# The first two weight tiles of the last layer's gated network: one order of half-products against another

**Profile.** The page is one execution under the profiler, slowest core; times in us unless marked ns, Lnnn a source line. Parts: engine busy times, 40 slices in busy tenths (PEclk is TensorE's granted clock), DMA queues, the critical chain, the costliest instruction groups (busy, mean ns, idle before and its releaser), DMA issues.

```text
span 1198.1 us, 22841 instructions
## 1 busy us (share of the span) xinstructions
PE 1080.1 (90%) x7400; PEld 936.2 (78%) x7400; DVE 739.8 (62%) x2271; ACT 616.9 (51%) x1463; POOL 621.0 (52%) x720
## 2 busy tenths in 40 slices
PE   4678897786799999999999999999999978999995
PEld 3356675555689998989989999999989856888884
DVE  3778787757666666565566656565665775433446
ACT  3468776743556665656666565666666531111110
POOL 1589798854535344534544454453445424544444
PEclk9799999987899999999999999999999988999998
DMA  7111212021001011001101110010100100111101
GB/s 256 59 62 42 64 47 62 2 102 53 36 2 54 1 37 54 35 0 53 35 0 53 35 47 6 35 53 0 35 0 2 53 1 27 53 54 53 53 1 70
DMA packets 36920, 50.38 MB, mean 42 GB/s; under 512 B 4835, under 2 KB 26225, under 8 KB 35827
## 3 DMA queue, kind: packets, MB, share of 16 engines
q1 hardware_dynamic: 36240, 49.27, 12.2%
q10 hardware_dynamic: 614, 0.29, 0.1%
HBM read 44.10 MB, written 5.24 MB: 41 GB/s over the span
## 4 chain that ended last, share of the span: by engine, by line
PE 61%; DVE 8%; ACT 4%; issue 4%; POOL 1%; DVEq 0%; ACTq 0%; POOLq 0%
PE bank L177 20%; PE bank L178 19%; PE bank L179 19%; PE bank L1455 2%; ACT prob L1624 1%; DVE q_sum L1725 1%; DVE q_sum L1720 1%; ACT q_rot L1591 1%; ACT q_rot L1590 1%; DVE pT_lo L1756 1%; DVE turn_tok L1243 1%; DVE post_six L1225 1%; DVE XT_lo L1313 1%; DVE pre_six L1225 1%; DVE acc L1243 0%
## 5 line engine op out<-in xcount | busy, mean ns | idle before, releaser
L177 PE MATMUL bank<-XT_hi,w_hi 128*128 128x256 f32 x768 | 221.6, 288 | 3.8 <-DVE XT_lo L1313 3.8
L178 PE MATMUL bank<-XT_lo,w_hi 128*128 128x256 f32 x768 | 218.3, 284 | 0.0
L179 PE MATMUL bank<-XT_hi,w_lo 128*128 128x256 f32 x768 | 218.1, 284 | 0.0
L177 PEld LDWEIGHTS bank<-XT_hi,w_hi 128*128 128x128 f32 x768 | 147.1, 192 | 4.0 <-DVE XT_lo L1313 4.0
L1624 ACT ACTIVATE prob<-prob,neg_max 128x128 f32<-128x128 f32 (+1 forms) x256 | 113.3, 444 | 67.6 <-DVE neg_max L1744 67.6
L179 PEld LDWEIGHTS bank<-XT_hi,w_lo 128*128 128x128 f32 x768 | 146.7, 191 | 0.0
L178 PEld LDWEIGHTS bank<-XT_lo,w_hi 128*128 128x128 f32 x768 | 146.7, 191 | 0.0
L1901 POOL TENSOR_SCALAR prob<-prob,row_inv 128x128 f32<-128x128 f32 (+1 forms) x256 | 137.3, 554 | 4.9 <-DVE row_inv L1752 4.9
L1893 POOL TENSOR_TENSOR q_rot<-q_rot,sin 128x512 f32<-128x512 f32 x64 | 82.3, 1287 | 86.7 <-ACT q_rot L1591 86.7
L1889 POOL TENSOR_TENSOR k_rot<-k_rot,sin 128x256 f32<-128x256 f32 x32 | 23.6, 738 | 177.0 <-ACT k_rot L1591 177.0
L425 POOL TENSOR_TENSOR prob_lo<-prob,prob_hi 128x768 f16<-128x768 f32 x64 | 105.1, 1645 | 15.9 <-ACT prob_hi L576 15.9
(11 more groups left out here) (195 smaller groups left out, 3219.0 us busy)
## 6 DMA issues: line engine op xcount, KB each, us to landing
wo_raw<-in_wo_dram SPq DMA_DIRECT2D x9, 1024.0 KB, 4.8
ffn_raw<-in_ffn_w_dram SPq DMA_DIRECT2D x11, 768.0 KB, 4.3
w_raw<-in_w_dram SPq DMA_DIRECT2D x8, 1024.0 KB, 6.2
q_aug<-q_bounce SPq DMA_DIRECT2D x112, 64.0 KB, 2.1
w_raw<-in_w_dram SPq DMA_DIRECT2D x8, 512.0 KB, 4.2
q_bounce<-q_stage SPq DMA_DIRECT2D x16, 192.0 KB, 2.0
X<-in_x_dram SPq DMA_DIRECT2D x4, 512.0 KB, 9.1
out_dram<-X SPq DMA_DIRECT2D x8, 256.0 KB, 2.0
```

Source lines behind the costliest of these rows:

```text
L177: pe.matmul(out, lh, rh, start=first, stop=False)
L178: pe.matmul(out, lh, rl, start=False, stop=False)
L179: return pe.matmul(out, ll, rh, start=False, stop=last)
```

**Timings so far.**

| what | value |
|---|---|
| time, median of 3 runs | 1199.25 us (1197.17 to 1200.18) |
| time of the profiled execution, and its span | 1199.91 us, 1198.1 us |
| TensorE busy | 1080.1 us, 90% of the span |
| VectorE, ScalarE, GpSimd busy | 739.8, 616.9, 621.0 us |
| mean granted clock of TensorE | 0.961 |
| share of TensorE in the chain that ended last | 61% |
| TensorE busy from 995 to 1000 us, and from 1000 to 1005 us | 4.36 us, 1.77 us |
| TensorE busy from 1010 to 1040 us | 30.00 us |

**Computes.**

```python
def _L1_ffn_ref(x, W_gate, W_up, W_down):
    xt = x.reshape(-1, x.shape[-1])
    up = xt @ W_up.T
    gate = jax.nn.silu(xt @ W_gate.T)
    y = gate * up @ W_down.T
    return y.reshape(out_shape)
...
x = x + _layernorm(_L1_ffn_ref(_layernorm(x, axis=-1), L1_ffn_W_gate, L1_ffn_W_up, L1_ffn_W_down), axis=-1)
```

**Patch.** On TensorE, the first two weight tiles are taken together: gate and up of tile 0 and of tile 1 for the first half of the tokens, then the turns of the last four token tiles, then gate and up of both for the second half, then the down product of tile 0. The two PSUM pairs and the two slots of `act_gate` and `h32` are used by weight tile instead of by half in these four turns. ScalarE, VectorE and GpSimd follow the same order; the lines of `pool` outside `step` stay as they are. From tile 2 on the order is the one of before. The hunks for the wait counts of the down product (`h_lo` by `turn_of`) and of the split (`used`) are left out here.

```diff
--- before.py
+++ after.py
@@ -1988,6 +1988,20 @@
     def ends(f):
         return isinstance(f, int) and f == FT - 1
 
+    def turn_of(f, c):
+
+        return c * 2 + f if isinstance(f, int) and f < 2 else f * C + c
+
+    def slot_of(f, c):
+
+        return f if isinstance(f, int) and f < 2 else c
+
+    def turns(f):
+
+        if not isinstance(f, int) or f >= 2:
+            return [(f, 0), (f, 1)]
+        return [[(0, 0)], [(1, 0), (0, 1), (1, 1)]][f]
+
     def sync(sp):
         sp.wait_ge(*room)
         for f in range(2):
@@ -2000,23 +2014,34 @@
         sp.dma_start(raw[(FT - 1) % 2][:, :], dram["ffn_w"][FT - 1]).then_inc(raw_in[(FT - 1) % 2], 16)
 
     def tensor(pe):
+        def gate_up(f, n, c):
+            pair = slot_of(f, c)
+            for up, done in ((0, gate_done), (1, up_done)):
+                if past(turn_of(f, c), 2):
+                    pe.wait_ge(h_done, turn_of(f, c) - 1)
+                for k in range(KD):
+                    cols = slice(k * 2 * P + up * P, k * 2 * P + up * P + P)
+                    xs = slice(c * TC, (c + 1) * TC)
+                    last = split_product(pe, ps[2 * pair + up][:, :], (w[n][0][:, cols], w[n][1][:, cols]),
+                                         (XT[0][:, k, xs], XT[1][:, k, xs]), k == 0, k == KD - 1)
+                last.then_inc(done, 1)
+
         def step(f, n):
-            pe.wait_ge(gu_lo, f + 1)
-            for c in range(C):
-                if isinstance(f, int) and f == 0:
-                    if c == 1:
-                        for t in range(NT // C, NT):
-                            stream.turn(pe, 1, t, t)
-                    pe.wait_ge(stream.lo_out, NT + (c + 1) * (NT // C))
-                for up, done in ((0, gate_done), (1, up_done)):
-                    if past(f, 1):
-                        pe.wait_ge(h_done, (f - 1) * C + c + 1)
-                    for k in range(KD):
-                        cols = slice(k * 2 * P + up * P, k * 2 * P + up * P + P)
-                        xs = slice(c * TC, (c + 1) * TC)
-                        last = split_product(pe, ps[2 * c + up][:, :], (w[n][0][:, cols], w[n][1][:, cols]),
-                                             (XT[0][:, k, xs], XT[1][:, k, xs]), k == 0, k == KD - 1)
-                    last.then_inc(done, 1)
+            if isinstance(f, int) and f == 0:
+                pe.wait_ge(stream.lo_out, NT + NT // C)
+            if isinstance(f, int) and f < 2:
+                pe.wait_ge(gu_lo, f + 1)
+                gate_up(f, n, 0)
+            if isinstance(f, int) and f == 1:
+                for t in range(NT // C, NT):
+                    stream.turn(pe, 1, t, t)
+                pe.wait_ge(stream.lo_out, 2 * NT)
+                gate_up(0, 0, 1)
+                gate_up(1, 1, 1)
+            if past(f, 2):
+                pe.wait_ge(gu_lo, f + 1)
+                for c in range(C):
+                    gate_up(f, n, c)
             if past(f, 1) and not ends(f):
                 down((f - 1,), f - 1, 1 - n)
 
...
@@ -2040,33 +2065,58 @@
         down((FT - 2, FT - 1), FT - 2, (FT - 2) % 2)
 
     def scalar(act):
+        def gate(f, c):
+            number, slot = turn_of(f, c), slot_of(f, c)
+            act.wait_ge(gate_done, number + 1)
+            if past(number, 2):
+                act.wait_ge(h_done, number - 1)
+            act.activation(act_gate[:, slot, :], ps[2 * slot][:, :], ACT.Silu).then_inc(gate_out, 1)
+
+        def high(f, n, c):
+            act.wait_ge(h_done, turn_of(f, c) + 1)
+            act.activation(h[n][0][:, c, :], h32[:, slot_of(f, c), :], ACT.Copy).then_inc(h_hi, 1)
+
         def step(f, n):
-            for c in range(C):
-                act.wait_ge(gate_done, f * C + c + 1)
-                if past(f, 1):
-                    act.wait_ge(h_done, (f - 1) * C + c + 1)
-                act.activation(act_gate[:, c, :], ps[2 * c][:, :], ACT.Silu).then_inc(gate_out, 1)
-                if c == 0 and isinstance(f, int) and f == 0:
-                    for t in range(NT // C, NT):
-                        stream.hi(act, 1, t, t)
-            for c in range(C):
-
-                act.wait_ge(h_done, f * C + c + 1)
-                act.activation(h[n][0][:, c, :], h32[:, c, :], ACT.Copy).then_inc(h_hi, 1)
+            if isinstance(f, int) and f == 0:
+                gate(0, 0)
+                high(0, 0, 0)
+            elif isinstance(f, int) and f == 1:
+                gate(1, 0)
+                high(1, 1, 0)
+                for t in range(NT // C, NT):
+                    stream.hi(act, 1, t, t)
+                for m in range(2):
+                    gate(m, 1)
+                for m in range(2):
+                    high(m, m, 1)
+            else:
+                for c in range(C):
+                    gate(f, c)
+                for c in range(C):
+                    high(f, n, c)
 
         over_tiles(act, step)
 
     def vector(dve):
+        def gated(f, c):
+            number, slot = turn_of(f, c), slot_of(f, c)
+            dve.wait_ge(gate_out, number + 1)
+            dve.wait_ge(up_done, number + 1)
+            if past(number, 2):
+                dve.wait_ge(h_lo, number - 1)
+            dve.tensor_tensor(h32[:, slot, :], ps[2 * slot + 1][:, :], act_gate[:, slot, :], ALU.mult).then_inc(h_done, 1)
+
         def step(f, n):
-            for c in range(C):
-                dve.wait_ge(gate_out, f * C + c + 1)
-                dve.wait_ge(up_done, f * C + c + 1)
-                if past(f, 1):
-                    dve.wait_ge(h_lo, (f - 1) * C + c + 1)
-                dve.tensor_tensor(h32[:, c, :], ps[2 * c + 1][:, :], act_gate[:, c, :], ALU.mult).then_inc(h_done, 1)
-                if c == 0 and isinstance(f, int) and f == 0:
-                    for t in range(NT // C, NT):
-                        stream.lo(dve, 1, t, t)
+            if isinstance(f, int) and f < 2:
+                gated(f, 0)
+            if isinstance(f, int) and f == 1:
+                for t in range(NT // C, NT):
+                    stream.lo(dve, 1, t, t)
+                for m in range(2):
+                    gated(m, 1)
+            if past(f, 2):
+                for c in range(C):
+                    gated(f, c)
             if past(f, 1) and not ends(f):
                 add(f - 1)
 
...
@@ -2111,12 +2161,18 @@
         split_gate_up(pl, 0, 0)
 
     def pool(pl):
+        def low(f, n, c):
+            pl.wait_ge(h_hi, turn_of(f, c) + 1)
+            pl.tensor_tensor(h[n][1][:, c, :], h32[:, slot_of(f, c), :], h[n][0][:, c, :].bitcast(F32), ALU.subtract).then_inc(h_lo, 1)
+
         def step(f, n, ahead=True):
-            for c in range(C):
-                pl.wait_ge(h_hi, f * C + c + 1)
-                pl.tensor_tensor(h[n][1][:, c, :], h32[:, c, :], h[n][0][:, c, :].bitcast(F32), ALU.subtract).then_inc(h_lo, 1)
+            for m, c in turns(f):
+                low(m, m if isinstance(f, int) and f < 2 else n, c)
+            if isinstance(f, int) and f == 1:
+                split_gate_up(pl, 2, 0)
             if ahead:
                 split_down(pl, f + 1, 1 - n)
+            if ahead and past(f, 1):
                 split_gate_up(pl, f + 2, n)
 
         split_down(pl, 0, 0)
```

More of the change, by code:

```diff
@@ L2032, in down @@
                     if t % (NT // C) == 0:
-                        pe.wait_ge(h_lo, tile * C + c + 1)
+                        pe.wait_ge(h_lo, turn_of(tile, c) + 1)
                     m = (n + number) % 2
@@ L2096, in split @@
         if past(f, 2):
-            pl.wait_ge(used, (f - 1) * count)
+            pl.wait_ge(used, 3 if isinstance(f, int) and f == 2 and count == C else (f - 1) * count)
         stand_apart(pl)
```

**Outcome.** Change in run time: +0.65%.

The changed kernel took 1207.9 us (median of 6 runs, 1204.35 to 1211.61) against 1199.72 us for the kernel before in the same comparison. The ratio is 1.0065 with a 95% interval of 1.0040 to 1.0091, that is 4.8 to 10.9 us slower. The profiled execution took 1207.23 us, its span is 1205.4 us (before: 1199.91 and 1198.1).

What follows compares the result with a forecast made beforehand. TensorE, never resting from 1006.44 us until about 1180 us, was the bound, so delay at the layer's start is paid at the end. Losses of 5.1 + 1.0 + 0.9 = 7.0 us gave 1206.2 us, between 1203.6 and 1208.4.

Steps and rivals of the forecast that it cites:

- No start before 1006.7 us: TensorE at tile 1's first product: GpSimd splits its weights only by 1006.73 us, so no earlier start than before (1006.44).
- Turns and wait: Turns, copies and subtractions behind tile 1's half-product: second half starts about 1018.5 us instead of 1013.4, 5.1 us lost.
- The second fall of the clock: TensorE idles 2.5 us before the second half; another clock fall would cost up to 1.5 us, counted as 1.0.
- The first fall: Tile 1's first products run at clock near 0.55 again; VectorE takes its up product 7.32 us after start, as before.
- Tile 2's weights: GpSimd splits gate and up of tile 2 only after step 1's three low parts, about 0.9 us too late.
- The way to the other side: Tile 1's weights split by 998.4 us: half-product fills the hole, clock holds, about 1195 us; faster by over 0.3%: chance 0.03.

**Why the prediction was right, and which terms were mis-sized.**

The forecast was 1206.2 us, between 1203.6 and 1208.4, slower with a chance of 0.92. Measured were 1207.9 us (median of 6), 0.4 to 0.9% slower than before. Direction, mechanism and range held. Two terms, both of the clock, were too small, and that for tile 2's weights a little. By the one pair of traces alone the loss was 9.1 us instead of the forecast 7.0, and 1199.25 + 9.1 = 1208.35 us would have been at the very edge of the range; that the median came out nearer than that, 8.2 us above the one of the kernel before, is in part luck.

**The main cause.** In the new order TensorE reaches tile 1's first product at 996.70 us, but GpSimd, which splits each weight tile into a high and a low part, still does that tile behind the last scales of the layer before and behind the down weights of tile 0, and is ready at 1004.92 us. TensorE takes its products and turns in the order of the program, and the turns of the last four token tiles now stand behind this product: their tokens are ready at 1001.60 us, and they run at 1013.42 us. So the hole in which they used to run stays empty, and they come out of it onto the path. Two runs show that it takes both. With the split of tile 1 moved ahead, into GpSimd's idle time, and nothing else, the changed kernel took 1195.61 us instead of 1207.9, a ratio to the kernel before of 0.9985 instead of 1.0065. With the split left late and only the turns put back ahead of the product, together with their copies and subtractions on ScalarE and VectorE, it took 1200.15 us, a ratio of 1.0017.

**No start before 1006.7 us.** The prediction said that tile 1's product starts no earlier than the second half did before. In the traces it starts 3.46 us behind VectorE's first gated product of the layer, where the second half started 3.12 us behind it before. That held, and costs 0.34 us.

**Turns and wait, 5.1 us with that late start.** The prediction had the turns and the copies and subtractions of their results, which now lie behind tile 1's product, delay the second half of the tokens. Between the gated products of tile 1's first half and tile 0's second half lie 1025.47 - 1013.69 = 11.78 us in the change. With TensorE's idle time filled by products that nobody reads, which hold its clock up, it is 1020.50 - 1010.16 = 10.34 us, and with no turns and no wait between them 5.57 us (1019.33 - 1013.76 in the kernel before). So turns and wait are 10.34 - 5.57 = 4.77 us, with the late start 5.11. The term was right. These are the third and fourth gated products of the kernel before:

```profile
1019.33 0.69 DVE L2066 TENSOR_TENSOR h<-bank,act_gate 128x512 f32<-128x512 f32 x1 [4.88 <-PE bank L179]
1024.90 0.69 DVE L2066 TENSOR_TENSOR h<-bank,act_gate 128x512 f32<-128x512 f32 x1 [4.88 <-PE bank L179]
```

**The second fall of the clock, 1.0 us.** The prediction had TensorE's clock fall again while it waits behind the turns. This was taken as "up to 1.5" and discounted, as if it might not come. It came: the windows show the granted clock at 0.79 in 1015 to 1020 us, and it costs 11.78 - 10.34 = 1.44 us.

**The first fall, 0 us in the sum: the step that failed.** The prediction took the slow stretch behind TensorE's first rest to be as long as before: it said that "VectorE takes its up product 7.32 us after the start, as before". It took 8.71 us. After the 8.28 us of rest 14 products ran 0.43 us apart (1.2 GHz) before the clock rose, where before, with turns in the hole, 7 did. That is 1.39 us more. But the full rest is not needed for it: with the turns back in the hole and a last wait of 2.23 us, 14 products were slow as well. What sets 7 or 14 is open. The Trainium skill, in "TensorE: Matmul & The Clock Gate", Part 1: The HAM clock gate, says that the number of cold products differs from run to run of the same kernel, with 6, 11 and 14 as its examples. The counts here lie in that span, but two traces with the change's order both show 14 here and two traces with the old order both show 7. In the block before, where no edit touches TensorE's work, a wait of 1.93 to 1.95 us (at 985.61 us in the kernel before) left 7 or 8 slow products in all seven traces, so there the count hardly varied from run to run. That speaks for the order of the work as the cause of 7 or 14 and does not show it.

**Tile 2's weights, 0.9 us.** The prediction had GpSimd split tile 2's weights too late, because three low parts stand ahead of them; it gave the 0.9 us without a working. TensorE waited 0.88 us for them after tile 0's down product. With their split put ahead of the low parts of the second half on GpSimd, the wait was gone and the end came 1.16 us sooner. The mechanism was right and the size a little small: from the last product ahead of the wait to the first behind it lie 1037.33 - 1036.07 = 1.26 us, and to the next one 0.34, where dense products lie 0.23 us apart, which makes 1.14 us.

The sum over one pair of traces, from VectorE's first gated product to the end: 0.34 (late start) + 1.39 (longer slow stretch) + 4.77 (turns and wait) + 1.44 (second fall) + 1.14 (tile 2's weights: 174.34 - 173.20 us from the fourth gated product to the end) + 0.02 (from the third gated product to the fourth) = 9.10 us, which is 203.88 - 194.78. The prediction had 7.0. The difference of the medians, 8.2 us, lies between, and its interval of 4.8 to 10.9 us holds both.

**The way to the other side.** The prediction put the time at about 1195 us if tile 1's weights were ready in time. With their split moved ahead it was 1195.61 us. That the two are so close is in part luck: the kernel before took 1198.41 us in the same comparison and not the 1199.25 us that the prediction started from. The reason given, that the clock holds, was only half right: the clock held in the hole, but TensorE then waited 3.80 us for the turned tokens and 8 products ran slow (7 in the kernel before). And against the kernel before, the gain can't be told from none (0.9985, 0.9966 to 1.0004); in the traces it is 194.78 - 193.65 = 1.1 us. The same split moved in the kernel before changed nothing (194.78 us both times).

**What to carry to other kernels.**

Before work is pulled forward into a hole on one engine, look at when every input of it is ready on the others: the product moved here needed weights that GpSimd had ready 8.28 us too late. In an in-order queue, the worse damage is to what stands behind the early but unready instruction; here the turns, which were ready and fitted the hole, cost 4.8 us with the wait for their results once they stood behind it, and 1.4 us more for the fall of the clock that followed. Put the unready work last, or move what it waits for first (here neither beat the kernel before clear of noise: ratios 1.0017 and 0.9985), and price each new wait of TensorE with the slow products that can follow it: 7 to 14 after the waits of 1.87 us and more of this layer, none after those of 0.9 us.

**What the runs showed of the hardware.**

The slow stretch after a rest did not follow the length of the last wait. These two lines, from the timeline of TensorE in the kernel before, are the last slow product after the rest and the first at full clock:

```profile
1009.16 0.54 PE L177 MATMUL bank<-XT_hi,ffn_w_hi 128*128 128x512 f32 x1
1009.54 0.39 PE L178 MATMUL bank<-XT_lo,ffn_w_hi 128*128 128x512 f32 x1
```

Here the clock is back at 1009.5 us, 3.1 us after the start at 1006.44, with 7 slow products; the last wait had been 1.87 us. With the turns put back ahead of tile 1's product it was 2.23 us and 14 slow products; with tile 1's weights split early, 3.80 us and 8. A wait of 2.77 us behind 4.2 us of work at full clock (the change, at 1018.10 us) gave 7, and the wait of 1.93 to 1.95 us in the block before gave 7 or 8 in all seven traces. Waits of 0.86 to 0.90 us in the middle of dense work left the clock at 1.00 in all four runs that had one. Filling TensorE's idle time in the change with products that nobody reads took all slow products away, and saved 4.15 us of the stretch.
